# A graph layer and a routed FFN on one core: 512-node blocks, features on partitions, weights stationary

### Which function is being tuned?

```python
def layernorm(x): return (x - x.mean(-1)) / sqrt(x.var(-1) + 1e-5)

# graph layer: each node, and the mean of its neighbours' rows
n = layernorm(x)
summed = segment_sum(n[src], dst, 10000)
mean = summed / max(degree, 1)[:, None]
x = x + relu(concat([n, mean]) @ w_gnn.T)          # w_gnn: 512 x 1024

# FFN: 8 experts of 64 hidden units, the best 2 of 8 by softmax
xf = layernorm(x)
probs = softmax(xf @ Wr + br)
cw = probs kept where they are among the top 2, else 0
for e in range(8):
    y += cw[:, e, None] * (relu(xf @ W1[e] + b1[e]) @ W2[e] + b2[e])
return x + y
```

### What was edited?

Blocks of 512 nodes take the place of tiles of 128, 20 of them, the last nodes first (the first block has the 272 nodes left over). The weights become the stationary operand, 128 x 128 at a time, and 512 nodes stream, so every result has features on partitions: the output of one product is the operand of the next, and the twelve row transposes are gone. The host hands in `x` transposed as well and turns the output back. The mean of each row is taken out of the weights instead (they are centred once, at the start). The first norm's factor is worked out from the rows of `x`, stored to DRAM, read back as a row on all partitions and multiplied in by GpSimd. The second norm's factor is not applied to the operand: x1 itself is split and multiplied, and rstd goes into the gate. For that, sums of squares run through ScalarE, VectorE and two more matmuls. Routing is done once for a block, 25 VectorE instructions with a dimension of four; logits and gates are turned by eight small transposes, and the gates are stored to DRAM and read back broadcast to 64 partitions each (1 MB in SBUF). GpSimd takes over four kinds of low part and the scaling: sixteen 128 x 512 operations a block. Edge sums stay per tile of 128.

What each engine does in one iteration (block i's graph product, block i-1's FFN), and the new products:

```diff
-            def product(bank, hi, lo, w_hi, w_lo, w_from, start, stop):
-                for c in range(KC):
-                    nc.tensor.matmul(bank[:, :], hi[:, c, :], w_hi[:, w_from + c, :], start=start and c == 0, stop=False)
-                    nc.tensor.matmul(bank[:, :], hi[:, c, :], w_lo[:, w_from + c, :], start=False, stop=False)
-                    last = nc.tensor.matmul(bank[:, :], lo[:, c, :], w_hi[:, w_from + c, :], start=False,
-                                            stop=stop and c == KC - 1)
...
+            def weight_mean(n):
+                pe.wait_ge(s_wload[2 * n], 16)
+                if n == 1:
+                    pe.wait_ge(s_wc, KC)
+                for c in range(KC):
+                    last = nc.tensor.matmul(yz[0][:, :], ones[:, :], w_stage[:, c, :], start=c == 0, stop=c == KC - 1)
+                last.then_inc(s_wmean, 1)
+
...
+            def gnn_chunk(k, i, kc, q):
+                n = width(q, 0)
+                hi, lo, at = (xs_hi, xs_lo, kc) if kc < KC else (mt_hi, mt_lo, kc - KC)
+                if kc < KC:
+                    if q is not None and q == 0 and kc == 0:
+                        pe.wait_ge(s_wlo, KC)
+                    pe.wait_ge(s_xslo, num(k, i, 4, kc + 1))
+                elif kc == KC:
+                    if q is not None and q == 0:
+                        pe.wait_ge(s_wlo, 2 * KC)
+                    pe.wait_ge(s_mtlo, num(k, i, 4, 4))
+                for oc in range(KC):
+                    if kc == 0:
+                        at_least(pe, s_out, num(k, i, 4, oc - 7))
+                    f = slice(oc * P, (oc + 1) * P)
+                    nc.tensor.matmul(yz[oc][:, 0:n], wg_hi[:, kc, f], hi[:, at, 0:n], start=kc == 0, stop=False)
+                    nc.tensor.matmul(yz[oc][:, 0:n], wg_hi[:, kc, f], lo[:, at, 0:n], start=False, stop=False)
+                    last = nc.tensor.matmul(yz[oc][:, 0:n], wg_lo[:, kc, f], hi[:, at, 0:n], start=False,
+                                            stop=kc == 2 * KC - 1)
+                    if kc == 2 * KC - 1:
+                        last.then_inc(s_zo, 1)
+                if kc < KC:
+                    last.then_inc(s_zk, 1)
...
+            def route(k, i, n):
+                pe.wait_ge(s_x1lo, num(k, i, 4, 4))
+                pe.wait_ge(s_sqlo, num(k, i, 1, 1))
+                at_least(pe, s_grow, num(k, i, 1))
+                for part in (x1_hi, x1_lo):
+                    for c in range(KC):
+                        nc.tensor.matmul(r_ps[0:R_COLS, 0:n], wrx[:, c, :], part[:, c, 0:n],
+                                         start=c == 0 and part is x1_hi, stop=False)
+                nc.tensor.matmul(r_ps[0:R_COLS, 0:n], sqw[:, :], sq_hi[:, 0:n], start=False, stop=False)
+                nc.tensor.matmul(r_ps[0:R_COLS, 0:n], sqw[:, :], sq_lo[:, 0:n], start=False, stop=True).then_inc(s_r, 1)
...
+            def hidden(k, i, hc, n):
+                f = slice(hc * P, (hc + 1) * P)
+                at_least(pe, s_hg, num(k, i, 4, hc - 1))
                 for c in range(KC):
+                    nc.tensor.matmul(hb[hc % 2][:, 0:n], w1_hi[:, c, f], x1_hi[:, c, 0:n], start=c == 0, stop=False)
+                    nc.tensor.matmul(hb[hc % 2][:, 0:n], w1_hi[:, c, f], x1_lo[:, c, 0:n], start=False, stop=False)
+                    nc.tensor.matmul(hb[hc % 2][:, 0:n], w1_lo[:, c, f], x1_hi[:, c, 0:n], start=False, stop=False)
+                if hc == 0:
+                    pe.wait_ge(s_rows, num(k, i, 1, 1))
+                nc.tensor.matmul(hb[hc % 2][:, 0:n], b1m[:, f], rows[:, 0:n], start=False, stop=True).then_inc(s_hd, 1)
+
...
+            def ffn_chunk(k, i, kc, n, follows):
+                if kc > 0:
+                    pe.wait_ge(s_hlo, num(k, i, 4, kc + 1))
+                for oc in range(KC):
+                    f = slice(oc * P, (oc + 1) * P)
+                    if kc == 0:
+                        if follows:
+                            pe.wait_ge(s_x1, num(k, i + 1, 4, oc + 1))
+                        else:
+                            pe.wait_ge(s_out, num(k, i - 1, 4, oc + 1))
+                        nc.tensor.matmul(yz[oc][:, 0:n], b2m[:, f], rows[:, 0:n], start=True, stop=False)
+                        if oc == 0:
+                            pe.wait_ge(s_hlo, num(k, i, 4, 1))
+                    nc.tensor.matmul(yz[oc][:, 0:n], w2_hi[:, kc, f], hd_hi[:, kc % 2, 0:n], start=False, stop=False)
+                    nc.tensor.matmul(yz[oc][:, 0:n], w2_lo[:, kc, f], hd_hi[:, kc % 2, 0:n], start=False, stop=False)
+                    last = nc.tensor.matmul(yz[oc][:, 0:n], w2_hi[:, kc, f], hd_lo[:, kc % 2, 0:n], start=False,
+                                            stop=kc == KC - 1)
+                    if kc == KC - 1:
+                        last.then_inc(s_yo, 1)
+                if kc < KC - 1:
+                    last.then_inc(s_yk, 1)
+
...
+            def iteration(k, i, q):
+                z, h = live(q, 0), live(q, -1)
+                n_h = width(q, -1)
+                if z:
+                    gnn_chunk(k, i, 0, q)
+                    gnn_chunk(k, i, 1, q)
+                if h:
+                    if q is not None and q == 1:
+                        pe.wait_ge(s_wrc, 6)
+                    route(k, i - 1, n_h)
+                if z:
+                    gnn_chunk(k, i, 2, q)
+                if h:
+                    turn_logits(k, i - 1, n_h)
+                if tile_live(q, 0, 3):
+                    sum_tile(k, i, 0)
+                if z:
+                    gnn_chunk(k, i, 3, q)
+                    gnn_chunk(k, i, 4, q)
+                    gnn_chunk(k, i, 5, q)
+                if tile_live(q, 1, 3):
+                    sum_tile(k, i, 1)
+                if z:
+                    gnn_chunk(k, i, 6, q)
+                if h:
+                    turn_gates(k, i - 1)
+                if z:
+                    gnn_chunk(k, i, 7, q)
+                if h:
+                    if q is not None and q == 1:
                         pe.wait_ge(s_wlo, 4 * KC)
+                        pe.wait_ge(s_bias, 6)
+                    hidden(k, i - 1, 0, n_h)
+                    hidden(k, i - 1, 1, n_h)
+                if tile_live(q, 2, 3):
+                    sum_tile(k, i, 2)
+                if h:
+                    ffn_chunk(k, i - 1, 0, n_h, z)
+                    hidden(k, i - 1, 2, n_h)
+                    ffn_chunk(k, i - 1, 1, n_h, z)
+                    hidden(k, i - 1, 3, n_h)
+                    ffn_chunk(k, i - 1, 2, n_h, z)
+                if tile_live(q, 3, 3):
+                    sum_tile(k, i, 3)
+                if h:
+                    ffn_chunk(k, i - 1, 3, n_h, z)
 
...
+                            sync.dma_start(rstd_rows[bass.ds(num(k, i + 1, W), W)].rearrange("(p j) -> p j", j=4),
+                                           rs_col[:, :]).then_inc(s_rs, 16)
+                            wait_apart(sync, (s_rs, num(k, i + 2, 16)))
+                            wait_apart(sync, (s_xs, num(k, i + 1, 4)))
+                            sync.dma_start(rstd_b[:, :], rstd_rows[bass.ds(num(k, i + 1, W), W)].unsqueeze(0).broadcast_to((P, W))
+                                           ).then_inc(s_rb, 16)
...
+                            wait_apart(sync, (s_grow, num(k, i, 1)))
+                            sync.dma_start(gate_rows[par, :, :], grow[64:64 + X, :]).then_inc(s_grd, 16)
+                            wait_apart(sync, (s_grd, num(k, i, 16)))
+                            for e in range(2):
+                                sync.dma_start(gate_b[e * F:(e + 1) * F, :, :],
+                                               gate_rows[par, :, :].rearrange("(c e) n -> e c n", e=2)[e].unsqueeze(0)
+                                               .broadcast_to((F, KC, W))).then_inc(s_gb, 16)
...
+            def own_scale(k, i, c, n):
+                pool.wait_ge(s_xc[c % 2], num(k, i, 32, 16 * (c // 2) + 16))
+                pool.wait_ge(s_rb, num(k, i, 16, 16))
+                pool.tensor_tensor(xst[:, c % 2, 0:n], xst[:, c % 2, 0:n], rstd_b[:, 0:n], op=ALU.mult).then_inc(s_xs, 1)
+
+            def own_lo(k, i, c, n):
+                pool.wait_ge(s_xshi, num(k, i, 4, c + 1))
+                pool.tensor_tensor(xs_lo[:, c, 0:n], xst[:, c % 2, 0:n], f32(xs_hi[:, c, 0:n]), op=ALU.subtract).then_inc(s_xslo, 1)
+
+            def hidden_lo(k, i, c, n):
+                pool.wait_ge(s_hhi, num(k, i, 4, c + 1))
+                pool.tensor_tensor(hd_lo[:, c % 2, 0:n], hid[:, c % 2, 0:n], f32(hd_hi[:, c % 2, 0:n]),
+                                   op=ALU.subtract).then_inc(s_hlo, 1)
+
+            def x1_low(k, i, c, n):
+                pool.wait_ge(s_x1hi, num(k, i, 4, c + 1))
+                pool.tensor_tensor(x1_lo[:, c, 0:n], ring[:, i % 2, c, 0:n], f32(x1_hi[:, c, 0:n]),
+                                   op=ALU.subtract).then_inc(s_x1lo, 1)
+
...
+            def mean_hi(k, i, j):
```

(248 more changed lines are left out.)

1192 lines of the change are left out of this document (623 added, 569 removed).

### Where does the old version spend its time?

How to read it: one execution, slowest core, us unless ns; L and a number is a source line. 1 busy time by engine, 2 the same in 40 slices (tenths; PEclk the granted TensorE clock), 3 DMA queues, 4 the chain that set the end, 5 groups by cost and what they waited for, 6 DMA issues and landing times.

```text
span 1365.0 us, 27888 instructions
## 1 busy us (share of the span) xinstructions
PE 1252.3 (92%) x6699; PEld 957.7 (70%) x6700; DVE 959.4 (70%) x3410; ACT 626.9 (46%) x1373; POOL 349.4 (26%) x336
## 2 busy tenths in 40 slices
PE   2125889999999999999999999999999999999997
PEld 2114667777777777777777777777777777777775
DVE  8635567777777777777777777777777777777763
ACT  2335445555555444444444444444444444444431
POOL 7644432222322222122112211221122112211100
PEclk9996789999999999999999999999999999999999
DMA  4312222222222222222222322222222222222100
GB/s 145 88 39 67 68 64 81 69 66 74 70 85 68 67 74 82 75 66 83 73 76 67 82 73 75 67 82 73 74 68 82 74 75 67 81 74 76 61 17 17
DMA packets 73028, 97.74 MB, mean 72 GB/s; under 512 B 29477, under 2 KB 39668, under 8 KB 72894
## 3 DMA queue, kind: packets, MB, share of 16 engines
q1 hardware_dynamic: 58120, 50.80, 13.3%
q0 software_dynamic: 14176, 45.64, 11.0%
q10 hardware_dynamic: 598, 0.07, 0.0%
HBM read 75.95 MB, written 20.60 MB: 71 GB/s over the span
## 4 chain that ended last, share of the span: by engine, by line
PE 87%; DVE 5%; issue 3%; ACT 2%; DMA 1%; POOL 1%; POOLq 0%; DVEq 0%; ACTq 0%; SPq 0%
PE h_ps L743 19%; PE z_ps L661 10%; PE z_ps L662 10%; PE z_ps L663 10%; PE t_ps L684 7%; PE y_ps L661 6%; PE y_ps L662 5%; PE y_ps L663 5%; PE m_ps L673 3%; PE r_ps L737 3%; PE h_ps L753 2%; PE y_ps L716 2%; DVE in_node L790 1%; PE r_ps L761 1%; ACT msg_hi L559 1%
## 5 line engine op out<-in xcount | busy, mean ns | idle before, releaser
L473 POOL TENSOR_TENSOR msg_lo<-msg,msg_hi 128x512 f16<-128x512 f32 x116 | 134.0, 1157 | 880.3 <-ACT msg_hi L559 880.2
L443 POOL DMA_INDIRECT in_node<-in_x,edge x158 | 159.7, 1011 | 41.4 <-issue 38.8
L661 PE MATMUL y_ps<-w_hi,ht_hi 128*128 128x512 f32 x316 | 133.4, 422 | 0.0
L661 PE MATMUL z_ps<-wg_hi,xt_hi 128*128 128x512 f32 x316 | 132.7, 420 | 0.1
L860 DVE BATCH_NORM_STATS2 stat_e<-in_node 128x6 f32<-128x512 f32 x174 | 111.9, 682 | 25.0 <-DMA in_node<-in_x,edge_further 22.2
L661 PE MATMUL z_ps<-wg_hi,mt_hi 128*128 128x512 f32 x316 | 125.6, 398 | 0.1
L662 PE MATMUL z_ps<-wg_lo,xt_hi 128*128 128x512 f32 x316 | 125.7, 398 | 0.0
L662 PE MATMUL z_ps<-wg_lo,mt_hi 128*128 128x512 f32 x316 | 125.3, 396 | 0.0
L663 PE MATMUL z_ps<-wg_hi,xt_lo 128*128 128x512 f32 x316 | 125.1, 396 | 0.0
L662 PE MATMUL y_ps<-w_lo,ht_hi 128*128 128x512 f32 x316 | 125.1, 396 | 0.0
L663 PE MATMUL z_ps<-wg_hi,mt_lo 128*128 128x512 f32 x316 | 124.9, 395 | 0.0
(11 more groups left out here) (152 smaller groups left out, 2756.0 us busy)
## 6 DMA issues: line engine op xcount, KB each, us to landing
x_in<-in_x SPq DMA_DIRECT2D x78, 256.0 KB, 2.6
out<-o_sb SPq DMA_DIRECT2D x78, 256.0 KB, 2.1
rdeg<-deg_rows SPq DMA_DIRECT2D x79, 64.5 KB, 2.9
in_node<-in_x,edge POOLq DMA_INDIRECT x158, 3.6
w_stage<-in_w_gnn SPq DMA_DIRECT2D x2, 1024.0 KB, 8.0
w_stage<-in_w SPq DMA_DIRECT2D x2, 1024.0 KB, 5.0
edge<-edge_list SPq DMA_DIRECT2D x79, 2.0 KB, 1.8
in_node<-in_x,edge_further POOLq DMA_INDIRECT x16, 3.5
```

The lines of the kernel that those rows point to most:

```text
L443: pool.indirect_dma_start(out=raw[:, slot, a, :], out_offset=None, in_=x[:, :], in_offset=bass.IndirectOffsetOnAxis(ap=edges[:, a, 0:1], a ...
L473: pool.tensor_tensor(msg_lo[:, a, :], msg[:, a, :], msg_hi[:, a, :], op=ALU.subtract).then_inc(s_mlo, 1)
L661: nc.tensor.matmul(bank[:, :], hi[:, c, :], w_hi[:, w_from + c, :], start=start and c == 0, stop=False)
```

### How long did it take before?

| | before |
|---|---|
| time, median of 3 runs | 1367.95 us (1366.52 to 1370.78) |
| span of the profiled execution | 1365.0 us |
| TensorE matmul busy | 1252.3 us (92%), 6699 instructions |
| VectorE busy | 959.4 us (70%), 3410 instructions |
| ScalarE busy | 626.9 us (46%), 1373 instructions |
| GpSimd busy | 349.4 us (26%), 336 instructions |
| chain that ended last, TensorE's share | 87% |
| 0 to 120 us: TensorE busy | 31.9 us |
| 120 to 200 us: TensorE busy, granted clock | 65.1 us of 80, 0.80 |
| 200 to 1200 us: TensorE busy, granted clock | all 1000 us, 1.00 |

### What happened to the run time?

New time over old: 1.2714, so slower.

The changed kernel takes 1740.32 us (median of 4 runs, 1737.79 to 1742.12) against 1368.56 us for the kernel before: 1.2714 times as long, 95% interval 1.2692 to 1.2735. The prediction was 1250 us, in 1170 to 1330, and faster.

The account below looks back on a forecast made before the run. The prediction took TensorE to bound the kernel: 1023 us for 19.53 blocks of 52.4 us, plus 166 us for set-up, first tiles and tail, gives 1189 us; stalls of about 60 us make 1250 us, range 1170 to 1330.

Parts of the forecast that it names:

- TensorE's own work: TensorE's matmuls and small transposes for 512 nodes: 52.4 us a block, 1023 us for 10,000 nodes, against 1199 us before.
- The stalls: New TensorE waits from GpSimd's operations, the gates' transfers and VectorE freeing the banks: 3 us a block, about 60 us.
- the gates' trip: Gates go to DRAM and back as a 1 MB broadcast; some 8 us of TensorE work cover both transfers.
- GpSimd in the hidden chain: Sixteen more operations of about 1.16 us, 18.5 us a block, with GpSimd inside gate, high part, low part.
- the wait for the banks: The end of an iteration waits for VectorE to free the banks; no size of its own.
- Set-up and tail: Set-up, first tiles and tail: 166 us kept, as many-edged tiles only move from start to end.
- The way to the slower side: In-order round trips cost 12 us in every block: period 64.4 us, time about 1425 us; chance of slower 0.09.

### Why was the prediction wrong?

**Main cause of the loss.** In the new order TensorE, which had run without a gap, stops four times in each steady iteration, 18.8 us in 79.0, and goes on at half clock after the long stops. The stops come from chains that pass through several engines' queues, each worked in order. Two of the chains hold a round trip through DRAM (the first norm's factor, the gates) and GpSimd's new operations; a third, the turned gates', holds VectorE instructions slowed by these; the fourth, ahead of the result banks, is mainly VectorE's own order. Leaving out both round trips took 1740 us to 1504; moving the output additions ahead in VectorE's order then gave 1455; and shortening GpSimd's sixteen operations, too, 1328, under the 1369 us of the kernel before. (These runs leave out the factor, the gates and most of the low parts, so they show what the waits cost, and not a time that a whole kernel reaches.) Neither the trips nor GpSimd is enough by itself: without the trips alone the kernel stays 10% slower than before, and with GpSimd's operations shortened alone, at 1599 us, 17%.

**TensorE's own work: right.** The forecast was 52.4 us for 512 nodes against 60.7, by counting matmuls at 0.23 us and leaving out the transposes. With both trips left out, the output additions first and GpSimd's operations cut to 16 columns, the iteration was 56.5 us, 3.6 of it waiting: 52.9. The saving is there, 7.8 us a block; the waits and the half clock, 26.1 us, give it back more than three times.

**The stalls: the step that failed.** The prediction saw the gates' trip, GpSimd in the hidden chain and the wait for the banks, and put "3 us a block, about 60 us" on them. It gave no working for the 3 us. The measured 18.8 us are 367 us over 19.53 blocks. Each of its three candidates was real and larger. For the gates it had some 8 us of TensorE's work as cover. In the iteration traced the cover was about 10 us, but the chain from the turned gates to the second layer took 15.9 (880.3 to 896.2 us): the gates' copy stood in ScalarE's queue until 883.5, the two broadcasts of 512 KB (6.1 us each from issue to landing) came behind a store, and VectorE, ScalarE and GpSimd behind them. TensorE waited 5.7 us a time for the second layer; with this trip alone left out the kernel took 1607 us. The banks cost 5.0 us, since the output additions stood behind a 3.9 us sum of squares and the last rows' statistics and factor; with both trips left out, moving them ahead of the statistics and the factor cut the wait from 4.9 to 1.7 us.

**The chain that was not priced at all** made the longest stop: the first norm's factor. In the iteration traced it was ready at 842.7 us, and its rows could be scaled only from 859.5 on. Half of that was SyncE's queue (the store was issued at 851.1), half the store and load, 4.16 and 3.92 us. The logits' copy has nothing to do with this factor; it only stands behind it in ScalarE's queue, and so TensorE waited 7.0 us a time before the turned logits. With this trip alone left out that wait fell to 1.2 us, and the kernel took 1635 us.

**The half clock: not priced.** After the stop at 838.4 to 843.3 us the granted clock was 0.50, TensorE's level of 1.2 GHz, and 13 matmuls came every 0.43 us before the pace of 0.23 returned. In this iteration 32 matmuls of 512 columns ran so, after three stops of 4.9 to 6.5 us: 32 x 0.2 = 6.4 us; after its stop of 1.2 us none did. Over the steady iterations the cost comes out the same: TensorE was busy 525.4 of 700 us, 59.3 an iteration, where the same work took 52.9 at a clock of 1.00. Of the 79.0 us, then, 52.9 are work, 19.7 idle time (the four stops and 0.9 of shorter gaps) and 6.4 half clock. The Trainium skill, "TensorE: Matmul & The Clock Gate", section "HAM oscillation — how this bites in real kernels", describes a loop in which every step starts cold after a wait for a transfer. The trace agrees for the two stops that stand behind a transfer (the third long one, before the banks, stands behind VectorE), with a mean clock of 0.86 against 1.00 before, and in the run with 3.6 us of waits an iteration it was 1.00 again.

**GpSimd: its time was right, its effect was not.** 1.16 us an operation was forecast and 1.27 measured, sixteen a block. At 42% busy it looks harmless.
**Set-up and tail: 29 us short.** 166 us were carried over; 1738.2 - 19.53 x 79.0 = 195. The first nodes have the most edges and now come last: the iterations before the final one took 94.0 and 118.5 us instead of 79.0, 54 us more, with TensorE waiting for the edges' messages (40.1 us from 1420 us on). What the other order of the tiles would give was not tried, so this part rests on the trace alone.

The account: 19.53 x (52.9 + 19.7 + 6.4) + 195 = 1738 us, the 195 being what is left over, where the forecast had 19.53 x (52.4 + 3) + 166. The way to the slower side that the prediction named, round trips at 12 us in every block and 1425 us, had the right price for the trips: leaving both out shortened the iteration by 12.9 us and the kernel by 236. It lacked the other half, some 13 us an iteration, that came from VectorE's order and GpSimd.

### What carries over to other kernels?

When an engine that was full is given less work, price the order of the work as well as the work: follow each chain through every queue that it passes, and add what already stands in those queues, above all behind a transfer that waits. An instruction that needs nothing from a round trip still pays for it if it stands behind one that does. A share of 42% on a helper engine says little; ask how many of its operations lie between two matmuls, and expect each long stop of TensorE to be paid for twice, once in waiting and once in the half clock after it (here 18.8 and 6.4 us an iteration).

### What did the runs show of the hardware?

- A 2 KB store to DRAM took 4.16 us and the 256 KB broadcast behind it 3.92 us. The 2 KB load of the edge list took 1.8 us (median) in the kernel before and 4.1 in the changed one, so size alone did not set these times.
- In VectorE's routing chain a cast (128x64) and a subtraction with two SBUF inputs (128x32) took 1.19 us where they fell beside GpSimd's operations of about that length, and 0.20 and 0.21 us when those were cut to 16 columns.
- In one iteration, after stops of 4.9 to 6.5 us, the next 9 to 13 matmuls of 512 columns came every 0.43 us, and then every 0.23; after a stop of 1.2 us none did. The mean granted clock between 300 and 1000 us was 0.86, and 1.00 in the run with both trips left out, outputs first and GpSimd's operations cut.
- A sum over four chunks (2048 elements a partition, read with a stride) took VectorE 3.89 us.
